# A chunked recurrence on one NeuronCore: coefficients by one running product, one transpose a block, sums in one bank, rows of sums in SBUF

## The chip, the cores and the metric

The kernel runs on all 8 cores of one Trainium2 chip. Each core runs the same program; the part that the change touches (a recurrence over all 16 batches) is done in full by each core, and only the stages behind it are split. The time is that of the slowest core in microseconds. Engines are named as in the profile: PE (TensorE; PEld are its weight loads), DVE (VectorE), ACT (ScalarE), POOL (GpSimd), SP (SyncE, which here only issues DMAs).

## What is computed

Two decoder layers with layer norms. The change lies in the cross attention of the first layer, which is a scan over 128 time steps, for 16 batches `b`, with a 128x128 matrix of weights each that decays and learns:

```python
lr = 1.0 / X.shape[-1]                       # 1/128
def step(W, x_t):
    pre = jnp.einsum('boi,bi->bo', W, x_t)
    y_t = jax.nn.sigmoid(pre)
    dW = jnp.einsum('bo,bi->boi', y_t, x_t) - (y_t ** 2)[..., None] * W
    W_new = W + lr * dW
    return (W_new, y_t)
_, m_traj = lax.scan(step, W_init, jnp.swapaxes(X, 0, 1))
```

So y(t) = sigmoid of a sum over all earlier steps: lr * y(s) * (x(s)·x(t)), each times the decays (1 - lr*y(r)^2) of the steps r between, and W_init*x(t) times all decays.

## The kernel before

`recurrence` keeps outputs `o` on the 128 partitions and works in 16 blocks (`NBLK`) of 8 steps (`C`). It has two parts with a barrier of all engines between them.

**Preparation.** X is normalized and transposed, the products x(s)·x(t) of each batch are made on PE (`fgp`), scaled by DVE into `GF` (`keep_grams`, L695, four times), and 15 small stores (L596) bring the 8x8 squares on the diagonal, for all batches, from `GF` to HBM (`gstore`). SP waits for the fourth `keep_grams` before the first of them. The barrier comes behind the fifteenth.

**The blocks.** DVE, ACT, PE, POOL and SP each run a loop over 16 blocks `k`, `j = k % 2`; what orders them is semaphores only. Within a block the 8 steps are a chain between DVE and ACT. In step `s`:

- ACT: `y` = sigmoid of `PN` (L900), written to columns 2 and 3 of row `s` of `YC` (columns 0 and 1 are constants), then `sq` = lr*y*y (L905)
- DVE, in this order: the scan (L965) that makes the next step's sum `PN` from `YC` and the row `s+1` of `W`; `gt` = products of `y` with the squares in `GW` for the steps behind the next (L977); the decay of those rows of `W`, times (1 - sq) (L981, `W` form); the decay of the coefficients of all steps so far (L981, `YC` form, 16 elements longer in each step, 128 in the last); the sum `W` + `gt` (L993), which the next scan waits for.

`W` holds, per step to come, batch and partition, the sum so far in columns 0 and 3, and in column 2 the product that the scan needs. It lies in PSUM, and its column 3 is read and written with a step of 16 bytes; `YC` lies in SBUF with the same step.

Between two blocks: PE transposes the decayed coefficients (L822), ACT copies them (`cTk`, L894), PE multiplies them with the masked products `gm` into `np` (L826), DVE adds `t0` to row 0 (L952, then L953 for the rest), and ACT makes the first y. `t0` (L943) is what came from older blocks (`rp` in PSUM) times the total decay; it runs beside that chain. For the far part, DVE takes the reciprocal of the total decay (L948, 16 elements), POOL makes `U` = coefficients times that (L764), PE transposes `U` a second time (L834), ACT copies it to `uTk` (L910), SP stores it in `UT` (L790), and PE adds 16 small matmuls of `UT` and `GF` into `rp` (L864) in each odd block from 3 on, with L868 behind them. In each even block POOL masks the products of two blocks (`gm` from `graw`, L753 and L757). POOL also copies y of each block to `YT` (L768). Before the barrier and in the blocks, matmuls on a still tile (`keep_clock`, L139) fill PE.

## Time and profile before

| | |
|---|---|
| median of 3 runs | 574.99 us (574.62 to 575.08) |
| the profiled execution | 576.22 us, span of its slowest core 574.4 us, the others 567.6 to 572.3 |
| busy over the span | PE 473.6, DVE 417.0, ACT 366.3, POOL 144.5 us |
| the blocks of the recurrence | from about 265 to 430 us |
| preparation | from about 236 to 265 us |

The span runs from the first to the last instruction of the slowest core; the execution's time has 1.8 us more around it. A busy share over the whole span says little here, since the stages have different limits; the rows below are therefore from stretches of the recurrence. In a row of the timeline the first number is the start, the second the duration, and what stands in brackets is how long the engine sat idle before it and who ended that.

### The profile page before, as it was taken

To read this page: it belongs to the slowest core of one execution; us is meant where nothing else is said; L and a number is where in the kernel's file an instruction comes from. 1 tells how busy PE (TensorE), PEld (TensorE's weight loads), DVE (VectorE), ACT (ScalarE), POOL (GpSimd) and SP (SyncE) were. 2 spreads that over 40 slices of the span, in tenths; PEclk is the share of its full clock that TensorE was granted. 3 is DMA by queue.
4 is the path that set the end of the run, shared out by engine and by line. 5 is a ranking of instruction groups with operands and counts; after the bars stand their busy time and mean duration, and the time that the engine had idled before them with its cause. 6 is when DMAs were issued, how large, how long until landed. Compare 5 with 4: busy or idle time off the path is not lost. (4 is left out here: it accounts for less than half of the span.)

```text
span 574.4 us, 9762 instructions; the slowest of 8 cores (567.6 to 574.4 us)
## 1 busy us (share of the span) xinstructions
PE 473.6 (82%) x2481; PEld 371.5 (65%) x2481; DVE 417.0 (73%) x1838; ACT 366.3 (64%) x1248; POOL 144.5 (25%) x181
## 2 busy tenths in 40 slices
PE   6999999999999999752367867977948369898996
PEld 3777888888888887541155765875844236655894
DVE  1699888999999997533777777777777785353665
ACT  2699999999999999412444344444444527383762
POOL 0244334434433334311111111112103562000000
PEclk8899999999999999976577576566588768897899
DMA  8770000000000000433012112113000000000000
GB/s 167 202 223 1 1 1 2 1 2 0 2 1 1 2 2 1 115 130 112 5 43 84 42 42 84 45 39 120 1 0 2 0 1 1 0 2 1 0 2 10
DMA packets 10919, 21.39 MB, mean 37 GB/s; under 512 B 4428, under 2 KB 7184, under 8 KB 10096
## 3 DMA queue, kind: packets, MB, share of 16 engines
q1 hardware_dynamic: 10784, 20.25, 12.4%
q10 hardware_dynamic: 80, 0.52, 0.4%
q8 instruction: 20, 0.33, 0.2%
q14 instruction: 35, 0.29, 0.2%
HBM read 19.79 MB, written 0.19 MB: 35 GB/s over the span
## 5 line engine op out<-in xcount | busy, mean ns | idle before, releaser
L394 ACT ACTIVATE a_P<-a_E,a_least 128x128 f32<-128x128 f32 x256 | 100.0, 396 | 0.0
L241 POOL TENSOR_TENSOR a_P<-a_P,a_rl 128x512 f32<-128x512 f32 x64 | 66.6, 1040 | 122.7 <-DVE a_rl L485 122.7
L900 ACT ACTIVATE rec_YC<-rec_PN 128x32 f32<-128x32 f32 x128 | 29.8, 233 | 60.0 <-DVE rec_PN L965 40.9
L492 DVE CUSTOM_DVE_ANT_0 a_E<-a_sp,causal 128x128 f32<-128x128 f32 x256 | 58.0, 283 | 0.2 <-PE a_sp L146 0.2
L444 DVE TENSOR_TENSOR a_ZL<-a_zp,a_ZH 128x512 fp32r<-128x512 f32 x57 | 39.5, 692 | 18.5 <-ACT a_ZH L380 16.6
L394 ACT ACTIVATION_READ_ACCUMULATOR a_P<-a_E,a_least 128x1 f32 x256 | 49.3, 193 | 0.0
L511 DVE TENSOR_TENSOR a_PTL<-a_tp,a_PTH 128x512 fp32r<-128x512 f32 x64 | 43.6, 682 | 3.2 <-ACT a_PTH L420 3.0
L523 DVE TENSOR_TENSOR a_OL<-a_op,a_OH 128x512 fp32r<-128x512 f32 x64 | 43.6, 682 | 1.0 <-ACT a_OH L426 1.0
L981 DVE SCALAR_TENSOR_TENSOR rec_YC<-rec_sq,rec_YC 128x16 f32<-128x16 f32 (+7 forms) x128 | 39.7, 310 | 5.8 <-ACT rec_sq L905 5.8
L965 DVE TENSOR_TENSOR_SCAN rec_PN<-rec_YC,rec_W 128x64 f32<-128x64 f32 x112 | 32.2, 287 | 14.1 <-ACT rec_YC L900 3.3
L864 PEld LDWEIGHTS rec_rp<-rec_GF,rec_UT 128*128 128x128 f32 x192 | 42.3, 334 | 0.0
L426 ACT CAST a_OH<-a_op 128x512 fp32r<-128x512 f32 x64 | 37.7, 590 | 6.1 <-PE a_op L146 3.1
L864 PE MATMUL rec_rp<-rec_GF,rec_UT 128*128 128x16 f32 x192 | 41.2, 365 | 0.0
L329 PE MATMUL a_tp<-ident,a_P 128*128 128x128 f32 x256 | 38.5, 272 | 0.7 <-POOL a_P L241 0.7
L822 PE MATMUL rec_ctp<-ident,rec_YC 128*128 128x128 f32 x15 | 7.3, 484 | 37.5 <-DVE rec_YC L981 37.4
L420 ACT CAST a_PTH<-a_tp 128x512 fp32r<-128x512 f32 x64 | 37.8, 591 | 0.3 <-PE a_tp L329 0.3
L329 PEld LDWEIGHTS a_tp<-ident,a_P 128*128 128x128 f32 x256 | 31.7, 141 | 9.2 <-POOL a_P L241 1.5
L380 ACT CAST a_ZH<-a_zp 128x512 fp32r<-128x512 f32 x57 | 33.4, 586 | 2.3 <-PE a_zp L146 2.3
L764 POOL TENSOR_TENSOR rec_U<-rec_YC,rec_RA 128x128 f32<-128x128 f32 x14 | 7.1, 504 | 101.5 <-DVE rec_RA L948 101.5
L905 ACT ACTIVATE rec_sq<-rec_YC 128x16 f32<-128x16 f32 x128 | 29.4, 230 | 4.1
L822 PEld LDWEIGHTS rec_ctp<-ident,rec_YC 128*128 128x128 f32 x15 | 3.0, 199 | 44.4 <-DVE rec_YC L981 44.4
L144 PE MATMUL a_op<-a_PTH,a_XSH 128*128 128x512 f32 x64 | 30.8, 481 | 0.3 <-DVE a_PTL L511 0.2
(326 smaller groups left out, 1338.8 us busy)
## 6 DMA issues: line engine op xcount, KB each, us to landing
rec_GW<-gstore SPq DMA_DIRECT2D x15, 512.0 KB, 3.7
DWT<-in_dwT SPq DMA_DIRECT2D x1, 1664.0 KB, 9.8
GP<-in_gpT SPq DMA_DIRECT2D x1, 1664.0 KB, 9.7
UP<-in_upT SPq DMA_DIRECT2D x1, 1664.0 KB, 13.2
CTXT<-in_ctxT SPq DMA_DIRECT2D x1, 1024.0 KB, 7.4
XT<-in_xT SPq DMA_DIRECT2D x1, 768.0 KB, 9.8
rec_UT<-rec_uTk SPq DMA_DIRECT2D x12, 64.0 KB
CTXT<-in_wk ACTq DMA_DIRECT2D x1, 512.0 KB, 5.7
```

The costliest lines, as they stand in the source:

```text
L241: nc.gpsimd.tensor_tensor(Pb[:, n % 3], Pb[:, n % 3], rl[:, n % 2, :].unsqueeze(2).to_broadcast([P, HU, S]), ALU.mult).then_inc(pn_ready, 1)
L329: ins = nc.tensor.transpose(tp[n % 2][:, h, :], Pb[:, n % 3, h, :], ident[:])
L380: nc.scalar.copy(ZH[:, m // 4 % 2, m % 4], z_bank(m)[:]).then_inc(zh_ready, 1)
L394: ins = nc.scalar.activation(Pb[:, n % 3, h, :], Eb[:, n % 2, h, :], ACT.Exp, scale=-1.0, bias=least[:, n % 2, h:h + 1], accum_out=total[: ...
L420: nc.scalar.copy(PTH[:, n % 2], tp[n % 2][:]).then_inc(pth_ready, 1)
L426: nc.scalar.copy(OH[:, n // 4 % 2, :, n % 4, :], op[n % 2][:]).then_inc(oh_ready, 1)
L444: nc.vector.tensor_tensor(ZL[:, m // 4 % 2, m % 4], z_bank(m)[:], ZH[:, m // 4 % 2, m % 4].bitcast(F32), ALU.subtract).then_inc(zl_ready, 1)
L492: ins = nc.vector.tensor_tensor_reduce(Eb[:, n % 2, h, :], sp[n % 2][:, h, :], nmask[:], 1.0, MOST, ALU.add, ALU.min, accum_out=least[:, n ...
L511: nc.vector.tensor_tensor(PTL[:, n % 2], tp[n % 2][:], PTH[:, n % 2].bitcast(F32), ALU.subtract).then_inc(ptl_ready, 1)
L523: nc.vector.tensor_tensor(OL[:, n // 4 % 2, :, n % 4, :], op[n % 2][:], OH[:, n // 4 % 2, :, n % 4, :].bitcast(F32), ALU.subtract).then_in ...
L864: ins = nc.tensor.matmul(rp[:, b, :], UT[:, b, :], GF[:, b, bass.ds(C * k + C, 2 * C)], start=False, stop=False, skip_group_check=True)
L981: decay = lambda to, src, m: nc.vector.scalar_tensor_tensor(to, square.to_broadcast([P, m, B]), 1.0, src, ALU.subtract, ALU.mult, reverse0 ...
```

## The change

Four edits that need one another:

- **Coefficients.** The coefficients are no longer decayed step by step. One running product `DC[s]` = `DC[s-1]` times (1 - sq) is kept, 16 elements a step, and the scaled output is `U` = y / `DC`, made by DVE itself: reciprocals of rows 0 to 5 (96 elements) in step 6, `U` of these rows behind it, then behind the last decay of step 7 the reciprocals of the last two rows (32 elements) and their `U`. POOL's product L764 goes.
- **One transpose a block.** Only `U` is transposed and copied to `uTk`; it serves the next block too.
- **Products in one bank.** Two banks `rp[0]`, `rp[1]` take turns, one for each pair of blocks. The next block's near products are added into the bank that holds the far ones, and DVE multiplies all of it by the total decay in one instruction (L923, L924 take the places of L943, L952, L953). The 16 far matmuls are 8 in each even and 8 in each odd block, with 10 and 30 filling matmuls in place of 40 in the even ones.
- **Where things lie.** `W` is in SBUF. `GF`, `gstore` and `GW` have the batch innermost, so that the store's pieces are contiguous and `keep_grams` writes with a step of 64 bytes.

```diff
-                GF = lsb("GF", [P, B, S + 2 * C])
+                GF = lsb("GF", [P, S + 2 * C, B])
-                YC = lsb("YC", [P, 2, 1 + C, B, 4])
+                YC = lsb("YC", [P, 2, C, B, 4])
+                DC = lsb("DC", [P, 2, C, B])
...
-                            sp.dma_start(gstore[k], GF[C * k:C * k + C, :, C * k:C * k + C]).then_inc(g_stored[k > GFIRST], 16)
+                            sp.dma_start(gstore[k], GF[C * k:C * k + C, C * k:C * k + C, :]).then_inc(g_stored[k > GFIRST], 16)
...
-                            nc.vector.tensor_scalar(GF[:, four(q), 0:S], fgp[q][:], LR, None, ALU.mult).then_inc(far_gram_kept, 1)
+                            nc.vector.tensor_scalar(GF[:, 0:S, four(q)].rearrange("p t b -> p b t"), fgp[q][:], LR, None, ALU.mult).then_inc(far_gram_kept, 1)
...
-                W = [lps(f"W{i}", [P, C, B, 4]) for i in range(2)]
+                W = [lsb(f"W{i}", [P, C, B, 4]) for i in range(2)]
...
-                        if k < NBLK - 2:
-
-                            pool.wait_ge(ra_ready, k + 1)
-                            need(pool, ut_ready, k)
-                            nc.gpsimd.tensor_tensor(U[:], coefs(j, slice(1, 1 + C)), RA[:].unsqueeze(1).to_broadcast([P, C, B]),
-                                                    ALU.mult).then_inc(u_ready, 1)
...
+                            dve.wait_ge(near_ready, k)
+                            sums = rp[k // 2 % 2][:, :, C * j:C * j + C].rearrange("p b t -> p t b")
+                            decayed = DC[:, 1 - j, C - 1, :]
+
+                            dve.wait_ge(d_ready, C * k)
+                            nc.vector.tensor_tensor(PN[:, :, 3], sums[:, 0, :], decayed, ALU.mult).then_inc(p_ready, 1)
+                            nc.vector.tensor_tensor(both(1), twice(sums[:, 1:C, :]),
+                                                    twice(decayed.unsqueeze(1).to_broadcast([P, C - 1, B])), ALU.mult).then_inc(pr_ready, 1)
+
+                        def reciprocals(rows):
+
+                            dve.wait_ge(d_ready, C * k + rows.stop)
+                            nc.vector.reciprocal(RA[:, rows, :], DC[:, j, rows, :]).then_inc(ra_ready, 1)
+
+                        def scaled(rows, halves):
+
+                            dve.wait_ge(ra_ready, 2 * k + halves)
+                            need(dve, ut_ready, k)
+                            return nc.vector.tensor_tensor(U[:, rows, :], fresh(j, rows), RA[:, rows, :], ALU.mult)
...
+                            if s == C - 2 and k < NBLK - 1:
+                                reciprocals(slice(0, C - 2))
 
                             dve.wait_ge(sq_ready, C * k + s + 1)
...
+                            need(dve, d_ready, C * k + s)
+                            before = DC[:, j, s - 1:s, :] if s else DC[:, 1 - j, C - 1:C, :]
+                            nc.vector.scalar_tensor_tensor(DC[:, j, s:s + 1, :], square, 1.0, before,
+                                                           ALU.subtract, ALU.mult, reverse0=True).then_inc(d_ready, 1)
...
+                            if s == C - 2 and k < NBLK - 1:
+                                scaled(slice(0, C - 2), 1)
+                            if s == C - 1 and k < NBLK - 1:
+                                reciprocals(slice(C - 2, C))
+                                scaled(slice(C - 2, C), 2).then_inc(u_ready, 1)
```

On DVE, from step 5 of a block to the first rows of the next one, before (L965 is the scan, L981 the decays, L943 is `t0`, L952 and L953 start the next block):

```order
L965 SCALAR_TENSOR_TENSOR rec_PN<-rec_YC,rec_W 128x64
L977 TENSOR_TENSOR rec_gt<-rec_GW,rec_YC 128x16
L981 SCALAR_TENSOR_TENSOR rec_W<-rec_sq,rec_W 128x16
L981 SCALAR_TENSOR_TENSOR rec_YC<-rec_sq,rec_YC 128x96
L993 TENSOR_TENSOR rec_W<-rec_W,rec_gt 128x16x2
L965 SCALAR_TENSOR_TENSOR rec_PN<-rec_YC,rec_W 128x64
L981 SCALAR_TENSOR_TENSOR rec_YC<-rec_sq,rec_YC 128x112
L981 SCALAR_TENSOR_TENSOR rec_YC<-rec_sq,rec_YC 128x128
L943 TENSOR_TENSOR rec_t<-rec_rp,rec_YC 128x128
L948 RECIPROCAL rec_RA<-rec_YC 128x16
L952 TENSOR_TENSOR rec_PN<-rec_np,rec_t 128x16
L953 TENSOR_TENSOR rec_W<-rec_np,rec_t 128x112x2
```

and the same place of the changed kernel (L948 is now the scan, L971 the running product, L930 the reciprocals, L936 makes `U`):

```order
L948 SCALAR_TENSOR_TENSOR rec_PN<-rec_YC,rec_W 128x64
L960 TENSOR_TENSOR rec_gt<-rec_GW,rec_YC 128x16
L967 SCALAR_TENSOR_TENSOR rec_W<-rec_sq,rec_W 128x16
L971 SCALAR_TENSOR_TENSOR rec_DC<-rec_sq,rec_DC 128x16
L976 TENSOR_TENSOR rec_W<-rec_W,rec_gt 128x16x2
L948 SCALAR_TENSOR_TENSOR rec_PN<-rec_YC,rec_W 128x64
L930 RECIPROCAL rec_RA<-rec_DC 128x96
L971 SCALAR_TENSOR_TENSOR rec_DC<-rec_sq,rec_DC 128x16
L936 TENSOR_TENSOR rec_U<-rec_YC,rec_RA 128x96
L971 SCALAR_TENSOR_TENSOR rec_DC<-rec_sq,rec_DC 128x16
L930 RECIPROCAL rec_RA<-rec_DC 128x32
L936 TENSOR_TENSOR rec_U<-rec_YC,rec_RA 128x32
```

L923 and L924, the first rows of the next block, stand behind these. Two reciprocals and two products, of 96 and 32 elements each, have come in ahead of PE's transpose, and the long decays have gone.

On PE, one even and one odd block before (L822, L834 transposes, L826 near product, L803 the products of x for two blocks, L844 and L868 sums from the last block, L810 and L811 the product of W_init, L864 the far ones, L139 fills):

```order
L822 MATMUL rec_ctp<-ident,rec_YC 128x128
L826 MATMUL rec_np<-rec_gm,rec_cTk 128x128
L803 MATMUL rec_gp<-XTt 128x384
L834 MATMUL rec_utp<-ident,rec_U 128x128
L803 MATMUL rec_gp<-XTt 128x256
L844 MATMUL rec_rp<-rec_gm,rec_uTk 128x16x8
L139 MATMUL rec_ctp<-still 128x128 x40
...
L810 MATMUL rec_rp<-rec_W0XH,rec_identR 128x256
L811 MATMUL rec_rp<-rec_W0XL,rec_identR 128x256
L864 MATMUL rec_rp<-rec_GF,rec_UT 128x16 x2
L834 MATMUL rec_utp<-ident,rec_U 128x128
L864 MATMUL rec_rp<-rec_GF,rec_UT 128x16 x14
```

and now, an even block and the odd one behind it:

```order
L827 MATMUL rec_utp<-ident,rec_U 128x128
L806 MATMUL rec_rp<-rec_gm,rec_uTk 128x16x8
L793 MATMUL rec_gp<-XTt 128x384
L793 MATMUL rec_gp<-XTt 128x256
L806 MATMUL rec_rp<-rec_gm,rec_uTk 128x16x8
L801 MATMUL rec_rp<-rec_W0XH,rec_identR 128x256
L802 MATMUL rec_rp<-rec_W0XL,rec_identR 128x256
L139 MATMUL rec_fill<-still 128x128 x10
L815 MATMUL rec_rp<-rec_GF,rec_UT 128x16 x8
L827 MATMUL rec_utp<-ident,rec_U 128x128
...
L139 MATMUL rec_fill<-still 128x128 x30
```

The second transpose is gone, and the far matmuls are spread over both blocks.

On SP, the end of the preparation before:

```order
L589 DMA rec_same<-in_same 128x128
L591 DMA GP<-in_gpT 128x3328
L591 DMA UP<-in_upT 128x3328
L596 DMA gstore<-rec_GF 128x1x8 x15
L576 UNCONDITIONAL_BRANCH
```

and now:

```order
L589 DMA rec_same<-in_same 128x128
L591 DMA GP<-in_gpT 128x3328
L591 DMA UP<-in_upT 128x3328
L596 DMA gstore<-rec_GF 8x128 x15
L576 UNCONDITIONAL_BRANCH
```

The fifteen stores have become two-dimensional, 8 pieces of 128 elements instead of 128 pieces of 8.

## Rows read from the trace of the kernel before

**Rows 1.** Stretches from L952 to L952: two odd blocks, one even between.

```profile
core 0: us, PE busy (x) PEld busy (x) DVE busy (x) ACT busy (x) POOL busy (x), PEclk, DMA share, GB/s
298.00:307.95 9.95, 9.47 (x41) 8.48 (x41) 7.56 (x37) 4.38 (x19) 0.85 (x2) 0.50 0.11 31
307.95:318.61 10.66, 6.17 (x52) 4.63 (x52) 8.17 (x37) 4.90 (x21) 2.57 (x4) 0.82 0.26 84
318.61:328.56 9.95, 9.47 (x41) 8.49 (x41) 7.56 (x38) 4.38 (x19) 0.85 (x2) 0.50 0.13 30
```

**Rows 2.** Timeline, from the last scan of a block to the next block's first sum.

```profile
304.76 0.29 DVE L965 TENSOR_TENSOR_SCAN rec_PN<-rec_YC,rec_W 128x64 f32<-128x64 f32 x1
...
305.35 0.23 ACT L905 ACTIVATE rec_sq<-rec_YC 128x16 f32<-128x16 f32 x1
...
305.67 0.42 DVE L981 SCALAR_TENSOR_TENSOR rec_YC<-rec_sq,rec_YC 128x128 f32<-128x128 f32 x1 [0.36 <-ACT rec_sq L905]
...
306.14 0.49 PE L822 MATMUL rec_ctp<-ident,rec_YC 128*128 128x128 f32 x1
...
306.67 0.27 ACT L894 COPY rec_cTk<-rec_ctp 128x128 f32<-128x128 f32 x1 [1.09 <-PE rec_ctp L822]
...
307.08 0.77 PE L826 MATMUL rec_np<-rec_gm,rec_cTk 128*128 128x128 f32 x2 [0.45 <-ACT rec_cTk L894]
...
307.95 0.19 DVE L952 TENSOR_TENSOR rec_PN<-rec_np,rec_t 128x16 f32<-128x16 f32 x1 [1.20 <-PE rec_np L826]
```

**Rows 3.** Groups of DVE by shape: count, busy us, mean ns, idle before.

```profile
L485 DVE RECIPROCAL a_rl<-a_total 128x4 f32<-128x4 f32 x64 | 10.5, 164 | 0.0
...
L948 DVE RECIPROCAL rec_RA<-rec_YC 128x16 f32<-128x16 f32 x14 | 3.5, 247 | 0.0
...
L981 DVE SCALAR_TENSOR_TENSOR rec_YC<-rec_sq,rec_YC 128x96 f32<-128x96 f32 x16 | 5.2, 324 | 0.0
...
L981 DVE SCALAR_TENSOR_TENSOR rec_YC<-rec_sq,rec_YC 128x16 f32<-128x16 f32 x16 | 2.9, 183 | 0.0
...
L981 DVE SCALAR_TENSOR_TENSOR rec_W<-rec_sq,rec_W 128x96 f32<-128x96 f32 x16 | 4.1, 256 | 0.0
...
L981 DVE SCALAR_TENSOR_TENSOR rec_W<-rec_sq,rec_W 128x16 f32<-128x16 f32 x16 | 2.8, 173 | 0.0
...
L977 DVE TENSOR_TENSOR rec_gt<-rec_GW,rec_YC 128x96 f32<-128x96 f32 x15 | 4.6, 307 | 0.0
...
L977 DVE TENSOR_TENSOR rec_gt<-rec_GW,rec_YC 128x16 f32<-128x16 f32 x15 | 2.4, 162 | 0.1
...
L935 DVE TENSOR_TENSOR rec_W<-rec_W0XH,rec_W0XL 128x224 f32<-128x224 f32 x1 | 0.4, 439 | 0.0
```

**Rows 4.** Timeline, the end of the preparation and the start of the blocks.

```profile
252.64 0.68 DVE L695 TENSOR_SCALAR rec_GF<-rec_fgp 128x512 f32<-128x512 f32 x1
...
253.40 10.63 SPq L596 DMA_DIRECT2D gstore<-rec_GF  x15
...
264.90 0.30 DVE L924 MEMSET rec_W<- 128x128 f32 x2 [11.57 <-PEq L576]
```

**Rows 5.** One line each, DMA issues: ns min/median/max, first and last start.

```profile
L596 SPq DMA_DIRECT2D gstore<-rec_GF x15: 655/655/824, 253.4 to 263.4; - x15
...
L1682 SPq DMA_DIRECT2D LW<-in_lwo x1: 315/315/315, 20.9 to 20.9; - x1
...
L1684 SPq DMA_DIRECT2D window<-in_window x1: 432/432/432, 22.7 to 22.7; - x1
```

**Rows 6.** Timeline, an even block while POOL masks; its rows of DVE.

```profile
289.86 1.01 POOL L753 TENSOR_TENSOR rec_gm<-rec_graw,rec_same 128x384 f32<-128x384 f32 x1 [2.88 <-ACT rec_graw L915]
...
290.50 0.50 DVE L977 TENSOR_TENSOR rec_gt<-rec_GW,rec_YC 128x64 f32<-128x64 f32 x1
...
290.82 0.78 POOL L757 TENSOR_TENSOR rec_gm<-rec_graw,rec_same 128x256 f32<-128x256 f32 x1
...
291.05 0.65 DVE L981 SCALAR_TENSOR_TENSOR rec_YC<-rec_sq,rec_YC 128x48 f32<-128x48 f32 x1
```

**Rows 7.** The scan's line: ns min/median/max, first and last start.

```profile
L965 DVE TENSOR_TENSOR_SCAN rec_PN<-rec_YC,rec_W x112: 286/287/289, 267.5 to 428.7; 128x64 f32<-128x64 f32 x112
```

**Rows 8.** Timeline, the last boundary, and two stretches of 1 us.

```profile
420.56 0.39 PE L822 MATMUL rec_ctp<-ident,rec_YC 128*128 128x128 f32 x1 [3.26 <-DVE rec_YC L981]
...
421.99 0.19 DVE L952 TENSOR_TENSOR rec_PN<-rec_np,rec_t 128x16 f32<-128x16 f32 x1 [1.07 <-PE rec_np L826]
...
306.00:307.00 1.00, 0.59 (x2) 0.20 (x1) 0.63 (x3) 0.27 (x1) 0.16 (x1) 0.50 0.27 66
...
420.00:421.00 1.00, 0.39 (x1) 0.20 (x1) 0.77 (x2) 0.04 (x2) 0.23 (x1) 1.00 0.00 0
```

More of the change, by code:

```diff
@@ L524, in _ @@
                                                     OH[:, n // 4 % 2, :, n % 4, :].bitcast(F32), ALU.subtract).then_inc(ol_ready, 1)
-        gstore = nc.dram_tensor("gstore", (NBLK, C, B, C), F32, kind="Internal").ap()
+        gstore = nc.dram_tensor("gstore", (NBLK, C, C, B), F32, kind="Internal").ap()
         def recurrence(XTt, YT, more_loads):
@@ new lines, in far @@
+                    def far(k, w, batches):
+                        for half_ in ut_landed:
+                            pe.wait_ge(half_, 8 * k)
+                        for b in batches:
+                            ins = nc.tensor.matmul(rp[w % 2][:, b, :], UT[:, b, :], GF[:, 2 * C * w:2 * C * w + 2 * C, b],
+                                                   start=False, stop=False, skip_group_check=True)
+                        return ins
+                    w0x(0).then_inc(rpb_ready, 1)
@@ L848, in slot @@
+                            if w + 1 < NBLK // 2:
+                                ins = w0x(w + 1)
+                                if w == 0:
+                                    ins.then_inc(far_ready, 1)
+                                else:
+                                    keep_clock(fill[:], 10, D)
+                                    far(k, w + 1, range(0, B // 2))
                             return
                         if k == NBLK - 1:
-                            keep_clock(ctp[:], 60, D)
+                            keep_clock(fill[:], 60, D)
@@ L852, in slot @@
                             return
-                        if first_pair:
-                            transpose_u()
-                        pe.wait_ge(t0_ready, k)
-                        ins = w0x(bass.ds(C * k + C, 2 * C))
-                        if not first_pair:
-                            for half_ in ut_landed:
-                                pe.wait_ge(half_, 8 * (k - 1))
-                            for b in range(B):
-                                if b == 2:
-                                    transpose_u()
-                                ins = nc.tensor.matmul(rp[:, b, :], UT[:, b, :], GF[:, b, bass.ds(C * k + C, 2 * C)],
-                                                       start=False, stop=False, skip_group_check=True)
@@ L866, in slot @@
-                        ins.then_inc(far_ready, 1)
-                        pe.wait_ge(ut_kept, k)
-                        nc.tensor.matmul(rp[:], uTk[:, 0, :], gm[0][:, 1:3, :].rearrange("p h (t b) -> p b (h t)", b=B),
-                                         start=False, stop=True, skip_group_check=True).then_inc(rp_ready, 1)
+                        from_block(k - 1, w + 1, slice(0, 2), slice(1, 3)).then_inc(rp_ready, 1)
+                        if w:
+                            far(k - 1, w + 1, range(B // 2, B)).then_inc(far_ready, 1)
@@ L891, in slot @@
                         if not first_block:
-                            act.wait_ge(ct_ready, k)
-                            nc.scalar.copy(cTk[:, 1 - j, :], ctp[:]).then_inc(ct_kept, 1)
+                            act.wait_ge(ut_ready, k)
+                            need(act, ut_landed[1 - j], min(8 * (k - 2 + j), 8 * FAR))
+                            nc.scalar.copy(uTk[:, 1 - j, :], utp[:]).then_inc(ut_kept, 1)
                         for s in range(C):
```

123 lines of the change are left out of this document (45 added, 78 removed).

## The prediction

> **What bounds the kernel now.** I read the stretches of the recurrence first, block by block [rows 1]: the distance from one block's L952 to the next is 9.95 us behind an odd block and 10.66 us behind an even one. DVE is busy 7.6 of 9.95 us, ACT 4.4, and PE's 9.5 us do not set the pace: its last sum of the odd block ends as the last decay does. The chain is DVE with ACT, step by step, and then the boundary. The timeline of a boundary [rows 2] shows it: from the last scan (304.76) to the transpose 1.38 us, which is y, sq and the decay of 128 elements; from the transpose to L952 1.81 us, which is transpose, copy and near product. The other 6.76 us of an odd block are six scan-to-scan steps and the first scan's delay. A second place does nothing but wait: SP issues fifteen stores in 10.63 us, and DVE starts the blocks only behind them, after 11.57 us of idling [rows 4]. Both places are on every core's path, so what they lose or gain is added to the time in full.
>
> **The change part by part.**
>
> *Stores.* An issue takes 0.655 us as it stands [rows 5]. Two-dimensional loads with contiguous rows took 0.315 us (32 rows) and 0.432 us (128 rows) [rows 5]; 8 rows of 128 are of that kind, and I take the middle, 0.374. 15 x 0.281 = **-4.2 us** (-3.3 with 0.432, -5.1 with 0.315; nothing if the issue doesn't care for the shape).
>
> *keep_grams.* It is 0.68 us for 512 elements and SP starts right behind the last [rows 4]. It will write with a step of 64 bytes. The nearest rows for steps in SBUF are the decays of DVE: `YC`, with a step of 16 bytes in SBUF, rises from 183 to 324 ns over 80 elements, 1.76 ns each, while `W` in PSUM with the same step rises from 173 to 256, 1.04 ns each [rows 3]. 512 x 0.72 = 0.37 us; the last two stand in line on DVE with nothing between them to hide it: **+0.7 us** (0 to 1.5).
>
> *The boundary.* This is the largest term. In step 6, DVE now issues a reciprocal of 96 elements, and ahead of the transpose one of 32. A reciprocal of 4 elements takes 164 ns and one of 16 takes 247 [rows 3]: at least 6.9 ns an element, where other instructions take 1 to 1.8. As 164 may be a floor that short ones share, the true slope may be higher, and I take 8 ns: 247 + 80 x 8 = 0.89 us, and 247 + 16 x 8 = 0.375 us. Now count from the last scan. The next instruction issues 0.20 us behind it, the reciprocal ends at 1.09, `U` of 96 elements (a product with y, read with a step of 16 bytes, as L977: 307 ns [rows 3]) waits for it and ends at 1.45; the last DC of 16 elements (at most 183 ns) overlaps its tail and ends at 1.53; the second reciprocal ends at about 1.94; `U` of 32 elements (some 0.19) at 2.18; the transpose starts at 2.23. Before it was 1.38 [rows 2], since DVE stood idle there and waited for sq; that cover is what hid such work, and it is less than half a us long. +0.85 us, 15 times: **+12.8 us**. Bounds: with the slope of ordinary instructions (1.04 ns) the first reciprocal ends before sq(7) does (305.58 in the timeline), and the chain is sq, DC, reciprocal, `U`, transpose at 1.71: +0.33, or +5 us in all. With 8.3 ns it is +0.9, or 13.5 us; +14 with longer waits between them. The rest of the boundary, transpose, copy, product, keeps its kind and size (1.81 us); L924 reads with steps like L935 (439 ns for 224 elements [rows 3]) and may hold the first scan by 0.05: **+0.8 us** for 15.
>
> *The steps.* Gone are the coefficients' longer decays: in steps 0 to 5 they are 0 to 80 elements longer than 16, together 240 elements x 1.76 ns = -0.42 us a block [rows 3]. Come are: the decay of `W` in SBUF with a step of 16 bytes, which I price as the `YC` form, 68 ns more at 96 elements and 10 more at 16 [rows 3], +0.23 us over six; the successor of the sum L993, 672 output elements with part of the step's price as L935 shows (its 224 elements take 439 ns, where 1.04 ns each on a base of 157 would be 390: 0.2 ns each) [rows 3], +0.13 us; and as the 16-element DC no longer covers the end of `W`'s decay, some 0.03 us a step is seen, +0.15. Sum +0.1 us, within what such counting can tell: **0**. Bounds: -0.12 us a block if the sum L993 costs no more (-2 us), +0.36 if it pays 0.72 ns on every element (+6 us).
>
> *POOL and DVE.* In an even block POOL's two maskings take 1.01 and 0.78 us, and while they run two DVE instructions with both inputs in SBUF take 0.50 and 0.65 us [rows 6], against 0.25 and 0.24 by the lines through rows 3. Those 0.66 us are nearly all of the 0.71 that an even block is longer [rows 1]. The scans, which take one input from PSUM, were never held: 286 to 289 ns in all 112, some of them during a masking [rows 7]. With `W` in SBUF every instruction of a step has two SBUF inputs. Then DVE stands for nearly all of 1.79 us, less one instruction that slips in between the two and one that is under way, say 0.3: 1.5 us, 0.8 more than before. Eight even blocks: **+6.4 us** (0 if it is as before; 8 x (1.79 - 0.71) = 8.6 at most). POOL's product `U`, which goes, ran while DVE waited, and is worth nothing.
>
> *PE.* All boundaries but the last ran at the low granted clock (0.50), the last at 1.00, where transpose to L952 took 1.43 us in place of 1.81 [rows 2, 8]. Filling matmuls now stand at the end of each odd block and ahead of the far ones in each even block, so some more boundaries may be at the high clock; five of 15 is my guess, 5 x 0.38 = **-1.9 us** (0 to -5.7). The far matmuls' second input has a step of 64 bytes now and may slow; the cover is ample, since eight of them take about half of what 16 took and the blocks get longer.
>
> **Sum.** -4.2 + 0.7 + 12.8 + 0.8 + 0 + 6.4 - 1.9 = +14.6 us on the profiled execution's 576.22, so 590.8; on the median 574.99, **589.6 us**.
>
> **The rivals.**
>
> - *Cheap reciprocals* (chance 0.10): their cost grows like other instructions', +5 us in place of 12.8: 581.8. For it speaks only that no long reciprocal is in the trace; against it the 83 ns between 4 and 16 elements.
> - *POOL holds no more than before* (0.12): its maskings fall between or wait for DVE themselves: 583.2. Against it are the two stretched rows in each even block, always just when POOL runs.
> - *PE's clock up nearly everywhere* (0.06): 589.6 - 3.8 = 585.8.
> - *DVE is quicker with `W` in SBUF, and the kernel faster* (0.15, of which 0.03 ends within 0.2% of no change). Some 304 DVE instructions use `W` (19 a block). If each loses the part of its time that is access to PSUM, the kernel breaks even at 14.6 / 304 = 48 ns each. The rows speak against so much: the shortest all-SBUF one takes 162, the shortest with `W` 173 ns [rows 3], 11 ns or 3.3 us in all. With a third of 173 ns, 58 each, it would be 17.5 us: 572. The page "VectorE: DVE Perf Modes" (The TRN2 errata) gives 58 cycles for SBUF and 120 for PSUM as the fixed part; an estimate from it is 65 ns each, 19.6 us, and 570 us. By that rule, this kernel would be faster; the rows of 16 elements do not show such a gap.
>
> Main case 0.57, with a range of its own from 585 to 596. Low end of the whole: both cheap terms missing together would be 575.4, cheap reciprocals alone 581.8; I set 578. High end: steps at +6 and nothing from the clock, 589.6 + 6 + 1.9 = 597.5. Range **578 to 598**. The measurement of this kernel tells about 0.2% (1.15 us) from no change: faster 0.12, same 0.03, slower 0.85, all from these cases.
>
> **What would show it.** L596 at 0.3 to 0.45 us and DVE idle about 8 us ahead of the blocks; the reciprocal of 96 elements near 0.9 us, and last scan to transpose 2.2 us; scans during a masking stretched to 0.5 us or more, even blocks over 12 us and odd ones near 10.8 from first sum to first sum; decays of `W` at 96 elements near 324 ns. I am wrong if that reciprocal takes under 0.5 us, if no scan is stretched, or if `W`'s decays get shorter than 256 ns at 96 elements.

## The result, and the profile after

The changed kernel takes 585.47 us (median of 4 runs, 585.16 to 585.71) against 575.04 us for the kernel before in the same comparison. The ratio is 1.0179, with a 95% interval of 1.0161 to 1.0196: slower by 10.4 us, where 14.6 were forecast. The profiled execution has a span of 582.9 us on its slowest core; the mean over the eight cores is 580.4 us against 570.8 before, +9.6. Here and below a median is of all executions of a kernel and a ratio only of those in which no half of the chip ran at a lower clock; where the two disagree, the ratio counts.

The boundary between two blocks is the first place to look. This is the timeline of the changed kernel from the last scan of an odd block to the next block's first sum (start, us, engine, line, what), the answer to [rows 2]:

```profile
305.09 0.29 DVE L948 TENSOR_TENSOR_SCAN rec_PN<-rec_YC,rec_W 128x64 f32<-128x64 f32 x1
305.30 0.73 DVE L930 RECIPROCAL rec_RA<-rec_DC 128x96 f32<-128x96 f32 x1
...
306.07 0.32 DVE L936 TENSOR_TENSOR rec_U<-rec_YC,rec_RA 128x96 f32<-128x96 f32 x1
306.30 0.17 DVE L971 SCALAR_TENSOR_TENSOR rec_DC<-rec_sq,rec_DC 128x16 f32<-128x16 f32 x1
306.50 0.35 DVE L930 RECIPROCAL rec_RA<-rec_DC 128x32 f32<-128x32 f32 x1
306.89 0.21 DVE L936 TENSOR_TENSOR rec_U<-rec_YC,rec_RA 128x32 f32<-128x32 f32 x1
...
307.15 0.33 PE L827 MATMUL rec_utp<-ident,rec_U 128*128 128x128 f32 x1 [1.75 <-DVE rec_U L936]
...
308.62 0.18 DVE L923 TENSOR_TENSOR rec_PN<-rec_rp,rec_DC 128x16 f32<-128x16 f32 x1 [1.52 <-PE rec_rp L806]
```

From the last scan to the transpose it is 2.06 us (2.39 behind block 1), where it was 1.38. DVE has no gap longer than 0.05 us in it: two reciprocals stand in a line in which DVE used to wait for `sq`. The transpose to the first sum is 1.47 us here. That is one of three boundaries out of 15 at the high granted clock (0.94 to 1.00 between the transpose and the first sum); the other twelve, at 0.50, take 1.73 us, against 1.81 at 0.50 before. In the trace before, one boundary of 15, the last, was at 1.00. Behind block 1, 0.24 us of the longer way to the transpose is a gap on DVE for which the profile shows no cause.

The groups of DVE by shape in the changed kernel (count, busy us, mean ns, idle before) answer to [rows 3]:

```profile
L930 DVE RECIPROCAL rec_RA<-rec_DC 128x96 f32<-128x96 f32 x15 | 10.9, 727 | 0.0
L960 DVE TENSOR_TENSOR rec_gt<-rec_GW,rec_YC 128x80 f32<-128x80 f32 x15 | 9.5, 631 | 0.0
L976 DVE TENSOR_TENSOR rec_W<-rec_W,rec_gt 128x192 f32<-128x192 f32 x16 | 5.7, 359 | 0.1
L924 DVE TENSOR_TENSOR rec_W<-rec_rp,rec_DC 128x224 f32<-128x224 f32 x15 | 5.7, 380 | 0.0
...
L930 DVE RECIPROCAL rec_RA<-rec_DC 128x32 f32<-128x32 f32 x15 | 5.3, 353 | 0.5
L967 DVE SCALAR_TENSOR_TENSOR rec_W<-rec_sq,rec_W 128x96 f32<-128x96 f32 x16 | 5.2, 326 | 0.0
...
L960 DVE TENSOR_TENSOR rec_gt<-rec_GW,rec_YC 128x96 f32<-128x96 f32 x15 | 4.6, 305 | 0.0
...
L695 DVE TENSOR_SCALAR rec_GF<-rec_fgp 128x512 f32<-128x512 f32 x4 | 4.1, 1017 | 4.7 <-PE rec_fgp L639 4.7
...
L967 DVE SCALAR_TENSOR_TENSOR rec_W<-rec_sq,rec_W 128x16 f32<-128x16 f32 x16 | 2.9, 181 | 0.0
```

The decay of `W` costs in SBUF what the prediction took from the `YC` form: 326 ns at 96 elements and 181 at 16. `L960` at 80 elements is the odd one: 631 ns, twice as long as at 96. It is held by POOL in every second block. The timeline of an even block of the changed kernel shows how, DVE's and POOL's rows together (the answer to [rows 6]):

```profile
310.46 1.06 POOL L750 TENSOR_TENSOR rec_gm<-rec_graw,rec_same 128x384 f32<-128x384 f32 x1 [4.35 <-ACT rec_graw L895]
310.64 1.04 DVE L960 TENSOR_TENSOR rec_gt<-rec_GW,rec_YC 128x80 f32<-128x80 f32 x1
311.59 0.90 POOL L754 TENSOR_TENSOR rec_gm<-rec_graw,rec_same 128x256 f32<-128x256 f32 x1
311.61 0.29 DVE L967 SCALAR_TENSOR_TENSOR rec_W<-rec_sq,rec_W 128x80 f32<-128x80 f32 x1
311.82 0.70 DVE L971 SCALAR_TENSOR_TENSOR rec_DC<-rec_sq,rec_DC 128x16 f32<-128x16 f32 x1
```

One DVE instruction for each masking lasts until that masking has ended (311.68 against 311.52, 312.52 against 312.49). No scan does, though `W` is now in SBUF; the scan's line in the changed kernel (ns min/median/max) answers to [rows 7]:

```profile
L948 DVE TENSOR_TENSOR_SCAN rec_PN<-rec_YC,rec_W x112: 290/292/293, 264.6 to 438.3; 128x64 f32<-128x64 f32 x112
```

The stretches from first sum to first sum, an odd block and an even one of the changed kernel, in the columns of [rows 1]:

```profile
298.38:308.62 10.24, 8.04 (x52) 7.47 (x52) 7.94 (x40) 4.25 (x18) 0.40 (x1) 0.67 0.18 59
308.62:320.38 11.76, 6.75 (x38) 5.51 (x38) 9.20 (x40) 4.88 (x20) 2.36 (x3) 0.65 0.15 52
```

I split each block into steps (first sum to last scan), last scan to transpose, and transpose to first sum, from the starts in the timelines:

| us | odd before | odd after | even before | even after |
|---|---|---|---|---|
| steps | 6.76 | 6.71 | 7.50 | 7.97 |
| last scan to transpose | 1.38 | 2.06 | 1.35 | 2.06 |
| transpose to first sum | 1.81 | 1.47 or 1.73 | 1.81 | 1.73 |
| block | 9.95 | 10.24 or 10.50 | 10.66 | 11.76 |

The stores gained what was expected. DVE's row in the timeline at the start of the blocks, and the line of the issues, answer to [rows 4, 5]:

```profile
262.07 0.40 DVE L904 MEMSET rec_W<- 128x128 f32 x2 [7.52 <-PEq L576]
```
```profile
L596 SPq DMA_DIRECT2D gstore<-rec_GF x15: 303/420/431, 254.6 to 261.0; - x15
```

### The profile page after: what moved, and what is told of

Same layout as the page of the kernel before. It is cut to its first block and busy times, and to the rows that moved or that the text cites. A ratio compares the mean times of both kernels' runs of the same rounds, so it can differ in the third digit from the quotient of the medians.

```text
span 582.9 us, 9703 instructions; the slowest of 8 cores (578.6 to 582.9 us)
## 1 busy us (share of the span) xinstructions
PE 470.0 (81%) x2457; PEld 372.8 (64%) x2457; DVE 428.6 (74%) x1869; ACT 365.6 (63%) x1234; POOL 139.9 (24%) x167
## 5 line engine op out<-in xcount | busy, mean ns | idle before, releaser
L827 PE MATMUL rec_utp<-ident,rec_U 128*128 128x128 f32 x15 | 6.7, 445 | 53.6 <-DVE rec_U L936 53.6
L948 DVE TENSOR_TENSOR_SCAN rec_PN<-rec_YC,rec_W 128x64 f32<-128x64 f32 x112 | 32.7, 292 | 13.2 <-ACT rec_YC L885 1.9
L827 PEld LDWEIGHTS rec_utp<-ident,rec_U 128*128 128x128 f32 x15 | 2.6, 173 | 56.3 <-DVE rec_U L936 56.3
L815 PEld LDWEIGHTS rec_rp<-rec_GF,rec_UT 128*128 128x128 f32 x192 | 36.7, 288 | 1.4
L815 PE MATMUL rec_rp<-rec_GF,rec_UT 128*128 128x16 f32 x192 | 35.6, 333 | 0.0
L758 POOL COPY YT<-rec_YC 128x128 f32<-128x128 f32 x16 | 6.4, 401 | 119.0 <-ACT rec_YC L885 119.0
L139 PE MATMUL rec_fill<-still 128*128 128x128 bf16 x330 | 34.4, 295 | 0.0
L139 PEld LDWEIGHTS rec_fill<-still 128*128 128x128 bf16 x330 | 33.0, 144 | 1.1 <-issue 0.3
## 6 DMA issues: line engine op xcount, KB each, us to landing
GP<-in_gpT SPq DMA_DIRECT2D x1, 1664.0 KB, 10.4
```

Source lines behind the costliest of these rows:

```text
L139: nc.tensor.matmul(bank_ap, still[:, 0:P], still[:, 0:columns], start=True, stop=True)
L815: ins = nc.tensor.matmul(rp[w % 2][:, b, :], UT[:, b, :], GF[:, 2 * C * w:2 * C * w + 2 * C, b], start=False, stop=False, skip_group_check ...
```

## The experiments

The theory of the prediction: the boundary pays for the reciprocals, the even blocks pay for longer holds since `W` in SBUF gives every DVE instruction two SBUF inputs, and the stores give some of it back. The rival for the second part came from the table above: scans are never held in the changed kernel, so the longer hold could come from *when* the maskings begin, not from where `W` lies.

### The layout alone

The kernel before with `GF`, `gstore` and `GW` laid out as in the change:

```
-gstore = nc.dram_tensor("gstore", (NBLK, C, B, C), F32, ...)
+gstore = nc.dram_tensor("gstore", (NBLK, C, C, B), F32, ...)
-GF = lsb("GF", [P, B, S + 2 * C])
+GF = lsb("GF", [P, S + 2 * C, B])
-GW = lsb("GW", [P, GRING, C, B, C])
+GW = lsb("GW", [P, GRING, C, C, B])
```

> The kernel before with one edit of the change alone: GF, gstore and GW with the batch innermost (two-dimensional stores, keep_grams with a step of 64 bytes). My theory: fifteen issues at 0.42 instead of 0.655 us give 3.9 us back, the slower keep_grams take about 0.7 of it, and the blocks stay as they were (odd 9.95, even 10.66 us), so 3.2 us less than before, about 571.8. Rival 1: the stores are not what the blocks wait for, and the time stays at 575. Rival 2: the far matmuls read GF with a step of 64 bytes and PE, which ends as the last decay does in an odd block, makes those blocks longer: odd blocks over 10.2 us and a gain under 1.5 us.

Measured: 571.39 us, ratio 0.9930 (0.9913 to 0.9948), 4.0 us faster. Its issue line and DVE's wait:

```profile
L596 SPq DMA_DIRECT2D gstore<-rec_GF x15: 303/420/432, 251.8 to 258.1; - x15
```
```profile
L924 DVE MEMSET rec_W<- 128x128 f32 x2 | 0.3, 165 | 7.4 <-PEq L576 7.4
```

The issues take 0.42 us in place of 0.655 and the idle time goes from 11.57 [rows 4] to 7.4 us. The blocks keep their lengths (9.93 and 10.66 us). This part of the change is a gain by itself, and near the 571.8 us expected. The other parts cost some 14.4 us together.

### The short reciprocal

The changed kernel with 16 elements in step 6 in place of 96 (rows 1 to 5 of the reciprocals are a constant 1 here):

```
+part = slice(0, 1) if rows.start == 0 else rows
-nc.vector.reciprocal(RA[:, rows, :], DC[:, j, rows, :])
+nc.vector.reciprocal(RA[:, part, :], DC[:, j, part, :])
```

> The changed kernel, but the reciprocals of step 6 are made for row 0 only (16 elements in place of 96); rows 1 to 5 keep a constant of 1, so U is not what it should be. My theory: the reciprocal of 96 elements (0.73 us) lies on the path from the last scan to the transpose; with 16 elements it ends ahead of sq, and that path shrinks from 2.06 to about 1.71 us, 15 times: 5 us less than the changed kernel, about 580.4. Rival: the path is set by sq, the second reciprocal and U alone, and the time stays within 1 us of 585.5.

Measured: 581.10 us, ratio 1.0099 (1.0081 to 1.0116), 4.4 us less than the changed kernel. The instruction lost 0.50 us, and the timeline shows that not all of it moves the boundary, since DVE waits for `sq` again (304.72 to 304.84):

```profile
303.93 0.29 DVE L950 TENSOR_TENSOR_SCAN rec_PN<-rec_YC,rec_W 128x64 f32<-128x64 f32 x1
304.14 0.23 DVE L932 RECIPROCAL rec_RA<-rec_DC 128x16 f32<-128x16 f32 x1
...
304.84 0.18 DVE L973 SCALAR_TENSOR_TENSOR rec_DC<-rec_sq,rec_DC 128x16 f32<-128x16 f32 x1
...
305.70 0.33 PE L827 MATMUL rec_utp<-ident,rec_U 128*128 128x128 f32 x1 [1.24 <-DVE rec_U L938]
```

Scan to transpose is 1.77 us, 0.29 less, 15 times 4.4 us, which is the whole difference (580.4 was expected, from a path of 1.71). The reciprocals are on the path, as the prediction said.

This kernel also gave a row that the changed one does not have. In one even block its maskings lay a little differently, and a scan was the instruction that stood (DVE's and POOL's row):

```profile
309.01 1.00 POOL L750 TENSOR_TENSOR rec_gm<-rec_graw,rec_same 128x384 f32<-128x384 f32 x1 [4.05 <-ACT rec_graw L895]
```
```profile
309.17 0.98 DVE L950 TENSOR_TENSOR_SCAN rec_PN<-rec_YC,rec_W 128x64 f32<-128x64 f32 x1
```

### Rows of sums back in PSUM, and masking left out

Two edits of the changed kernel:

```
-W = [lsb(f"W{i}", [P, C, B, 4]) for i in range(2)]
+W = [lps(f"W{i}", [P, C, B, 4]) for i in range(2)]
```

> The changed kernel with W back in PSUM, all else as changed. My theory has two parts: the masking of POOL holds two DVE instructions for 1.3 us beyond their own time in each even block against 0.66 before (some 0.5 us in the block's length, 4 us in all), and the decays of W cost 0.23 us more a block in SBUF (some 3 us): together 7 us less than the changed kernel, about 578.5. If only what POOL holds counts, 581.5; if only the step in SBUF counts, 582.5. Rival, by which VectorE is quicker on SBUF: slower than the changed kernel, by up to 19 us.

```
+c = slice(0, 1) if k else slice(0, CB)
-nc.gpsimd.tensor_tensor(gm[0][:], graw[0][:], same[:] ...)
+nc.gpsimd.tensor_tensor(gm[0][:, :, c], graw[0][:, :, c], same[:, c] ...)
```

> The changed kernel, but from block 1 on POOL masks one column of each part of the products only (the rest stays as block 0 left it), so that its two maskings are a fraction of a us; all waits stand. My theory: the 1.26 us by which the steps of an even block are longer than those of an odd one are what POOL's maskings hold, so even blocks become as long as odd ones (about 10.5): 1.26 x 7 or 8, 9 to 10 us less than the changed kernel, about 576. Rival: part of it is the copies that ACT makes in steps 1 and 2 of the even blocks or PE's longer queue, and then it is 5 us or less.

Measured: with `W` in PSUM 581.41 us, ratio 1.0104 (1.0083 to 1.0125), 4.1 us less than the changed kernel. Without masking 577.35 us, ratio 1.0037 (1.0023 to 1.0051), 8.1 us less. In the second, even blocks' steps are as short as the odd ones' (6.75 and 6.71 us), so the masking accounts for all that an even block's steps are longer. The gain is less than the 9 to 10 us expected: the hold was 1.22 us in seven blocks, 8.5 us, as block 0 still masks in full.

With `W` in PSUM the steps take 6.50 us in odd and 7.65 in even blocks. The difference of 1.15 us is nearly the 1.26 with `W` in SBUF and not the 0.74 of the kernel before. The same two instructions stand, in this timeline with `W` in PSUM:

```profile
308.98 1.04 DVE L960 TENSOR_TENSOR rec_gt<-rec_GW,rec_YC 128x80 f32<-128x80 f32 x1
...
310.09 0.60 DVE L971 SCALAR_TENSOR_TENSOR rec_DC<-rec_sq,rec_DC 128x16 f32<-128x16 f32 x1
```
```profile
308.86 1.00 POOL L750 TENSOR_TENSOR rec_gm<-rec_graw,rec_same 128x384 f32<-128x384 f32 x1 [4.60 <-ACT rec_graw L895]
309.94 0.72 POOL L754 TENSOR_TENSOR rec_gm<-rec_graw,rec_same 128x256 f32<-128x256 f32 x1
```

So far this speaks for the rival: the longer hold is there without `W` in SBUF. Of the 4.1 us, 0.21 x 15 = 3.2 us are the cheaper decays of `W`. The 578.5 us expected was missed, because the shorter hold did not come. The 581.5 named there for the hold alone fits by number only: it is the decays that were gained.

### Rows of sums in SBUF alone

The kernel before with nothing changed but `W`'s place:

```
-W = [lps(f"W{i}", [P, C, B, 4]) for i in range(2)]
+W = [lsb(f"W{i}", [P, C, B, 4]) for i in range(2)]
```

> The kernel before with one edit alone: W in SBUF. The theory of the prediction: any instruction with two SBUF inputs is held by a masking, so in this kernel, where the first masking starts under the sum L993 and ahead of the scan, the scan is held: some scans take 0.5 us or more, and the steps of even blocks exceed those of odd ones by about 1.3 us instead of 0.75, 4 us in all, with 0.2 us a block on top for the decays of W (3 us): 582 to 583. Rival, that each masking holds one instruction and which one depends on the moment at which it starts alone: no scan over 300 ns, the excess stays at 0.75, and only the 3 us of the decays are seen: about 578.

Measured: 584.88 us (583.77 to 585.57), ratio 1.0174 (1.0156 to 1.0192), +9.8 us. That is more than either theory gave, and alone as much as the whole change. Its timeline in an even block, all engines:

```profile
312.21 1.03 POOL L753 TENSOR_TENSOR rec_gm<-rec_graw,rec_same 128x384 f32<-128x384 f32 x1 [2.88 <-ACT rec_graw L915]
312.29 1.13 DVE L993 TENSOR_TENSOR rec_W<-rec_W,rec_gt 128x160 f32<-128x160 f32 x1
...
313.19 0.81 POOL L757 TENSOR_TENSOR rec_gm<-rec_graw,rec_same 128x256 f32<-128x256 f32 x1
313.52 0.63 DVE L965 TENSOR_TENSOR_SCAN rec_PN<-rec_YC,rec_W 128x64 f32<-128x64 f32 x1
```

and its scan's line:

```profile
L965 DVE TENSOR_TENSOR_SCAN rec_PN<-rec_YC,rec_W x112: 291/292/632, 267.1 to 436.3; 128x64 f32<-128x64 f32 x112
```

The same two instructions in the kernel before, beside the masking that starts at 289.86 [rows 6]:

```profile
289.86 0.33 DVE L993 TENSOR_TENSOR rec_W<-rec_W,rec_gt 128x160 f32<-128x160 f32 x1
290.29 0.29 DVE L965 TENSOR_TENSOR_SCAN rec_PN<-rec_YC,rec_W 128x64 f32<-128x64 f32 x1
```

Here the prediction's mechanism is at work: the sum L993 and the scan, which ran through a masking unharmed while `W` was in PSUM, stand now, the scan in each of the seven even blocks 2 to 14. An even block's steps take 8.20 us, an odd one's 7.00. So the rival is not the whole truth either.

### The same pair without masking

To part the hold from the rest, the masking was cut to one column in the kernel before and in the one with `W` in SBUF, and in the changed one with `W` in PSUM (the edit is that shown above for `L750`, here also at L753 and L757).

> The kernel before, in which GpSimd masks one column instead of 64 from the second block on (its share of the computation is left out, all else stands). Theory: the 0.75 us by which an even block is longer than an odd one are the masking's, so the even blocks' steps come down from 7.50 to 6.75 us and seven such blocks give 5.2 us: 569.8 us. Rival: the even blocks are longer because of their other extra work (ACT's copies of the sums of grams), then about 575 us.

> The kernel before with the rows of sums in SBUF, and GpSimd masks one column instead of 64 from the second block on (that part of the computation is left out). If rows of sums in SBUF cost only the 16-byte steps of the decays (0.25 us a block in the trace, 3.75 us in 15 blocks) and a longer hold (0.45 us in each even block, gone here), this is 3.7 us above the kernel before without masking: about 573.5 us. If the 9.8 us measured for the placement alone hold something else besides, the masking takes only its 1.2 us from seven blocks: about 576.5 us.

> The changed kernel with the rows of sums back in PSUM, and GpSimd masks one column instead of 64 from the second block on (that part of the computation is left out). With the masking gone, what PSUM gives is the decays' step alone, 0.21 us in each of 15 blocks: 577.35 - 3.2 = 574.2 us. If the placement had cost mainly through holds, this stays at 577 us. Against the kernel before without masking the reciprocals (15 x 0.68 = 10.2 us) stand alone beside the stores (-3.9) and the shorter transpositions (-1.6): 4.7 us more than that one.

Measured: 571.47 us, ratio 0.9928 (0.9912 to 0.9944); 576.02 us, ratio 1.0014 (0.9997 to 1.0031); 572.97 us, ratio 0.9961 (0.9947 to 0.9975). Steps in us, odd and even, with what the masking adds to an even block (the same block without it taken off), and the ratio to the kernel before:

| | with masking | without | hold in an even block | ratios |
|---|---|---|---|---|
| old coefficients, `W` in PSUM (before) | 6.76, 7.50 | 6.76, 6.86 | 0.64 | 1, 0.9928 |
| old coefficients, `W` in SBUF | 7.00, 8.20 | 7.00, 7.07 | 1.13 | 1.0174, 1.0014 |
| new coefficients, `W` in PSUM | 6.50, 7.65 | 6.50, 6.51 | 1.14 | 1.0104, 0.9961 |
| new coefficients, `W` in SBUF (after) | 6.71, 7.97 | 6.71, 6.75 | 1.22 | 1.0179, 1.0037 |

Read down the hold: either edit alone adds 0.5 us to it, both together 0.58. They are two ways to the same loss, since the two maskings take only 1.8 to 2.0 us in all and no more can be lost than they last. The first way is `W`'s place: more instructions can be caught. The second is time. ACT's rows suggest why the maskings meet a catchable instruction so early in the changed kernel. First the changed kernel, then the one before, ACT from the first sigmoid of an even block:

```profile
308.84 0.23 ACT L885 ACTIVATE rec_YC<-rec_PN 128x32 f32<-128x32 f32 x1 [1.05 <-DVE rec_PN L923]
...
309.91 0.47 ACT L895 COPY rec_graw<-rec_gp 128x384 f32<-128x384 f32 x1
```
```profile
308.18 0.23 ACT L900 ACTIVATE rec_YC<-rec_PN 128x32 f32<-128x32 f32 x1 [1.24 <-DVE rec_PN L952]
...
309.38 0.27 ACT L910 COPY rec_uTk<-rec_utp 128x128 f32<-128x128 f32 x1 [0.71 <-PE rec_utp L834]
...
309.94 0.46 ACT L915 COPY rec_graw<-rec_gp 128x384 f32<-128x384 f32 x1
```

The copy of the transposed `U` has left step 0, so the copy of the sums comes 1.07 us behind the first sigmoid and not 1.76. The masking then starts during the scan of step 1 (310.46, the scan at 310.43) with the product `gt` of 80 elements next, whose inputs are both in SBUF. Before it started at the sum L993 and ran 0.6 us beside it and a scan, both with an input in PSUM, before `gt` was caught.

That this accounts for the holds can be added up. What the two caught instructions last beyond their usual time is, in the blocks shown, 0.25 + 0.41 = 0.66 us before, 0.80 + 0.34 = 1.14 with `W` in SBUF alone, 0.76 + 0.43 = 1.19 with the new coefficients and `W` in PSUM, and 0.76 + 0.53 = 1.29 in the changed kernel, against holds of 0.64, 1.13, 1.14 and 1.22. No run moved the start of the maskings and nothing else, so that the copy that left step 0 is the cause of the earlier start is read from these rows and not shown by an experiment.

Then the rest of the table's differences: `W` in SBUF costs 0.24 us of steps with the old coefficients and 0.21 with the new; the new coefficients save 0.26 us.

None of the three expectations was met. The kernel before without masking is at 571.3 by its ratio, not 569.8: an even block keeps 0.10 us of other work (a wait for ACT behind its copies). The one with `W` in SBUF was expected at 573.5, or at 576.5 if the placement cost something besides decays and hold, and came to 576.0. The last one was expected 4.7 us above the kernel before without masking and is 1.9 above; the expectation forgot that the new coefficients save 0.26 us of steps, 3.9 us in 15 blocks, which leaves 0.8.

The old coefficients without masking, `W` in SBUF against PSUM, stand 4.9 us apart where 3.7 were worked out, so that of the +9.8 us of `W` in SBUF alone, 4.9 need no masking and 4.9 do. In traces of four cores each (0, 1, 3 and 5), fourteen blocks take 150.8 to 151.3 us with `W` in SBUF and 142.2 to 144.6 before: 7.2 us on the mean. Of them 7 x (0.24 + 0.70) = 6.6 are steps, and the rest are boundaries: on one core before, the typical even block's boundary takes 1.41 us at the high clock, while with `W` in SBUF that of all four takes 1.81. By the mean over the cores the whole is 9.2 us, so some 2 us stand ahead of these blocks or behind them. Block 0 is longer by 0.85 us and the last block by 0.24; the remaining 0.9 us are not explained.

### More filling matmuls

The changed kernel with 40 and 60 filling matmuls in place of 10 and 30:

```
-keep_clock(fill[:], 10, D)
+keep_clock(fill[:], 40, D)
-keep_clock(fill[:], 30, D)
+keep_clock(fill[:], 60, D)
```

> The changed kernel with more filling matmuls: 40 in place of 10 in even blocks, 60 in place of 30 in odd ones. At the low granted clock it takes 1.73 us from the transpose to the next first sum, at the high one 1.47, and 3 of 15 boundaries had the high one. Theory: what PE does late in a block sets the clock at the boundary, and with more of it some 10 of 15 get the high one: 7 x 0.26 = 2 us less than the changed kernel. Rival: the far matmuls or the filling run into the boundary and PE is late for the transpose: no gain or a loss.

Measured: 586.92 us, ratio 1.0214 (1.0194 to 1.0234), 1.5 us more than the changed kernel. The expected gain did not come, the rival's loss did. The mean granted clock rose from about 0.83 to 0.866, and all seven boundaries behind the odd blocks 1 to 13 came at the high clock (granted 0.96 to 1.00, 1.41 to 1.47 us). Four of those paid more than they gained, since PE was still filling when `U` was ready. Its timeline at one of them:

```profile
305.10 1.54 PE L139 MATMUL rec_fill<-still 128*128 128x128 bf16 x20
...
305.51 0.21 DVE L936 TENSOR_TENSOR rec_U<-rec_YC,rec_RA 128x32 f32<-128x32 f32 x1
...
306.48 0.28 PE L827 MATMUL rec_utp<-ident,rec_U 128*128 128x128 f32 x1
```

The transpose starts 0.76 us behind the end of `U`. Scan to transpose is 2.61 to 3.23 us in those four, where in the others but the first it is 2.06, against 0.26 to 0.32 us that the clock gives.

### What the experiments point to

First the kernel before with the new layout and only two stores ahead of the barrier, thirteen behind it:

```
-for k in range(1, NBLK):
+for k in range(1, GFIRST + 1):
     sp.dma_start(gstore[k], GF[C * k:C * k + C, C * k:C * k + C, :]) ...
...
+for k in range(GFIRST + 1, NBLK):
+    sp.dma_start(gstore[k], GF[C * k:C * k + C, C * k:C * k + C, :]) ...
```

> A better version: the kernel before with the change's layout of GF, gstore and GW, and only the first two stores ahead of the barrier; the other thirteen are issued by SP behind it, after the loads of the windows of blocks 1 and 2. Theory: all engines waited for SP's issues, so thirteen of about 0.45 us each come off the path: 5.9 us less than with the layout alone (571.4), about 565.5. Rival: the load of the first window, which now has only two stores' time to wait behind, or the later stores hold up ACT in block 0: half the gain or less.

Then the same with DVE doing the masking straight from PSUM, at the boundary, while it waits for the transpose and the near product. ACT's copies `graw` and POOL's two instructions are gone, and the sums of grams come one block earlier:

```
+def mask():
+    dve.wait_ge(gram_ready, k + 1)
+    nc.vector.tensor_tensor(gm[j][:], gp[j][:, 0:3 - j, :], same[:] ..., ALU.mult)
...
-nc.gpsimd.tensor_tensor(gm[0][:], graw[0][:], same[:] ...)
-nc.gpsimd.tensor_tensor(gm[1][:], graw[1][:], same[:] ...)
-nc.scalar.copy(graw[s - 1][:], gp[s - 1][:, 0:4 - s, :])
```

> The version before this one, and the masking taken from POOL: DVE multiplies the products straight from PSUM with the mask while it waits for the near product at each boundary (384 or 256 elements, about 0.56 or 0.42 us, where it is idle 1.2 us), ACT's two copies of them go, and PE makes the products of an even block one block earlier. Theory: even blocks lose the 0.75 us that POOL's maskings hold and become as long as odd ones, 8 x 0.7 = 5.6 us less than the version before this one, about 560. Rival: the masking is not hidden (0.5 us a boundary, 15 times) and takes all of it back.

Measured: 565.34 us, ratio 0.9831 (0.9815 to 0.9847), and 560.79 us, ratio 0.9755 (0.9740 to 0.9770). Both hit what was expected. In the first, DVE's wait ahead of the blocks is 1.3 us:

```profile
254.89 0.30 DVE L928 MEMSET rec_W<- 128x128 f32 x2 [1.31 <-PEq L576]
```

In the second (its core 0), the masking fills DVE's wait for the near product; a boundary and the stretch of an even block:

```profile
312.36 0.49 PE L814 MATMUL rec_ctp<-ident,rec_YC 128*128 128x128 f32 x1
...
312.91 0.49 DVE L923 TENSOR_TENSOR rec_gm<-rec_gp,rec_same 128x384 f32<-128x384 f32 x1
...
314.17 0.19 DVE L947 TENSOR_TENSOR rec_PN<-rec_np,rec_t 128x16 f32<-128x16 f32 x1 [0.76 <-PE rec_np L818]
```
```profile
294.43:304.24 9.81, 5.96 (x52) 4.78 (x52) 7.80 (x39) 4.28 (x19) 0.86 (x2) 0.85 0.21 63
```

The transpose to the first sum is still 1.81 us with the mask in it, and the even block is down from 10.66 to 9.81 us: 0.74 us in its steps, now 6.76, and 0.10 at a boundary whose granted clock was 0.63 in place of 0.50. This version is 24.7 us faster than the changed kernel and 14.1 faster than the one before.

## Why the prediction was right, and where it missed

The sign, the main case and the largest term were right; the move is 10.4 us where 14.6 were forecast. The time of 585.5 us lies at the very edge of the main case (585 to 596) and next to two rivals (583.2 for a hold as before, 585.8 for a clock that is up nearly everywhere), so the time alone does not tell that the main case held; the rows do, and for one of its terms they say otherwise. Point by point, by the trace of the slowest core of each (core 0 before, core 5 after; the terms sum to +9.2 us, the span rose by 8.5; over all cores the mean rose by 9.6):

| term | forecast | shown |
|---|---|---|
| stores | -4.2 | -4.05 (idle 11.57 to 7.52) |
| `keep_grams` | +0.7 | +0.66 (two of 1.02 against 0.69) |
| boundary, reciprocals | +12.8 | +10.8 (2.06 against 1.34 to 1.39, 15 times, and 0.33 more behind block 1) |
| L924 holds the first scan | +0.8 | 0 (380 ns, first sum to scan 0.56 against 0.57) |
| steps | 0 | -0.7 (6.71 against 6.76) |
| POOL and DVE | +6.4 | +4.1 (8 x (1.26 - 0.75)) |
| PE | -1.9 | -1.6 |

- **Stores and `keep_grams`**: right, and shown alone by the layout's experiment (-4.0 where the two terms sum to -3.5).
- **The boundary**: the mechanism was right, the size 2.0 us too high. The reciprocal of 96 elements took 727 ns, not 0.89 us. Its slope between 32 and 96 elements is (727 - 353) / 64 = 5.8 ns an element, under the 6.9 that the prediction had taken for a lower bound from 4 and 16 elements [rows 3]. That the cover was the wait for `sq` was right, and the short reciprocal showed it from the other side: 0.50 us less work moved the transpose by 0.29.
- **The steps**: 0 by two terms that cancel, -0.42 against +0.51. The experiments measured them apart as -0.26 and +0.21 to +0.24. The first is 0.6 of its forecast, the second 0.4 to 0.5, and the row that priced the decays of `W` in SBUF was exact. The sum of `W` costs nothing more in SBUF (359 ns for 192 elements, 366 in PSUM).
- **POOL and DVE**: this term is the one whose working failed, by 2.3 us. The prediction said that with `W` in SBUF DVE stands for nearly all of both maskings, 1.5 us a block, and that scans would be stretched. The hold is 1.22 us, and no scan is stretched, which the prediction itself had named as a sign of being wrong. What the runs showed in its place is one instruction for each masking, one with both inputs in SBUF that comes while it runs, until it ends. It is not always the first: the decay of `W` that starts 0.02 us behind the second masking (311.61 against 311.59) took its usual 0.29 us, and the one behind it was held. The runs also showed a hold that grows by 0.5 us in two ways, by `W`'s place or by the new coefficients. The prediction had the first and did not see the second, which by ACT's rows is the copy that leaves step 0, so that the maskings start earlier. In the changed kernel the second does nearly all of it: with `W` in PSUM the hold is 1.14. The mechanism as stated is real where the maskings start late, and stretched scans are to be seen there (632 ns). "SBUF — State Buffer" of the Trainium skill (Who interferes with whom) says that a DVE instruction with two SBUF inputs and a GpSimd instruction that reads SBUF exclude each other for their whole length, that one with a single SBUF input does not contend outside the two-port modes, and that order of issue decides. These traces agree: 1.04 us in place of about 0.28 under a masking of 1.06, and scans at 286 to 289 ns while `W` was in PSUM.
- **PE**: the total was about right, not its parts. Three boundaries came at the high clock, not five, and gave 0.8 us (0.26 each, against the other twelve). At fourteen the transpose and the product end 0.08 us sooner, 1.1 us. The last boundary lost 0.3, since it had the high clock before and has it no more (1.43 to 1.73 us). That all boundaries but the last were at the low clock held for core 0; on core 3 of the same execution six more had 0.83 to 1.00.
- **The rivals**: reciprocals as cheap as other instructions would have been 5 us; they are 10.8. DVE is not quicker with `W` in SBUF: at 16 elements 181 ns against 173, at 96 elements 326 against 256, and the sum of 192 elements shows no gain. By the table of "VectorE: DVE Perf Modes" of the Trainium skill (The TRN2 errata), with 62 cycles less for SBUF, `W` in SBUF alone should have been faster; it is 9.8 us slower. The rival took its 65 ns from that table alone, though the section goes on to put the measured fixed part of an SBUF instruction at about 150 cycles in place of 58.

Still open are about 0.9 us of what `W` in SBUF alone costs, the 0.24 us behind block 1, and why the maskings themselves vary from 0.72 to 0.90 us for 256 elements (the longest is the one beside which a decay with both inputs in SBUF ran at its usual length).
